# The softmax's small tiles of a fused LoRA and gated sign FFN kernel, moved from SBUF to spare PSUM columns

**Profiler page.** The page is one execution under the profiler, slowest core; times in us unless marked ns, Lnnn a source line. Parts: engine busy times, 40 slices in busy tenths (PEclk is TensorE's granted clock), DMA queues, the critical chain, the costliest instruction groups (busy, mean ns, idle before and its releaser), DMA issues.

```text
span 449.6 us, 7080 instructions
## 1 busy us (share of the span) xinstructions
PE 393.4 (88%) x2134; PEld 208.3 (46%) x2135; DVE 263.6 (59%) x443; ACT 211.7 (47%) x355; POOL 221.9 (49%) x205
## 2 busy tenths in 40 slices
PE   0879999999599999898699999888699999897794
PEld 0766666544244445454344544454344454442331
DVE  5754533477944365378934473479834475459785
ACT  1567864566334333565333524565343433562342
POOL 3360205339903990049905980069706995029522
PEclk9999999999999999999999999999999999998698
DMA  7999976316464343445463254446473244622256
GB/s 262 411 412 412 412 287 232 145 68 213 173 206 155 125 186 108 175 186 190 183 223 151 93 187 168 150 158 228 154 262 100 89 185 158 217 95 93 109 208 244
DMA packets 40942, 87.79 MB, mean 195 GB/s; under 512 B 4698, under 2 KB 5850, under 8 KB 38618
## 3 DMA queue, kind: packets, MB, share of 16 engines
q1 hardware_dynamic: 40922, 87.53, 53.3%
HBM read 53.67 MB, written 33.55 MB: 194 GB/s over the span
## 4 chain that ended last, share of the span: by engine, by line
PE 64%; issue 9%; DVE 9%; ACT 6%; DMA 5%; POOL 4%; SPq 1%; ACTq 1%; DVEq 0%
PE ps_m L810 21%; PE ps_pre L962 16%; PE ps_x_T L787 9%; PE ps_p_T L796 7%; DMA x_rows<-in_L_ffn_weight_dram 5%; PE ps_oscale L960 4%; POOL x_rows L435 4%; ACT scaled L544 3%; DVE x_rows L750 3%; DVE ps_pre L759 2%; PE ps_pre L810 2%; ACT x_T L466 1%; PE ps_pre L830 1%; PE ps_p_T L804 1%; PE ps_oscale L830 1%
## 5 line engine op out<-in xcount | busy, mean ns | idle before, releaser
L435 POOL TENSOR_TENSOR x_rows<-x_rows,bias_rows 128x512 f32<-128x512 f32 x128 | 162.5, 1301 | 42.8 <-PE ps_x_T L787 42.8
L759 DVE TENSOR_TENSOR ps_pre<-ps_pre,scaled 128x512 f32<-128x512 f32 x124 | 86.4, 697 | 142.0 <-ACT scaled L544 99.4
L962 PE MATMUL ps_pre<-m_rows,p_T 128*128 128x512 f32 x256 | 135.9, 612 | 22.5 <-DVE x_rows L750 22.2
L466 ACT ACTIVATE x_T<-ps_x_T 128x512 f32<-128x512 f32 x128 | 74.8, 596 | 130.5 <-PE ps_x_T L787 111.5
L402 POOL TENSOR_TENSOR g_full<-a_cols,in_scale_entry 128x512 f32<-128x512 f32 x32 | 42.5, 1331 | 149.4 <-DVE g_parts L621 147.9
L810 PE MATMUL ps_m<-sign_w_T,g_parts 128*128 128x512 f16 x448 | 103.7, 379 | 3.3 <-ACT scaled L544 3.3
L544 ACT ACTIVATE scaled<-ps_oscale 128x512 f32<-128x512 f32 x128 | 76.2, 596 | 31.3 <-PE ps_oscale L960 30.4
L787 PEld LDWEIGHTS ps_x_T<-ident,x_rows 128*128 128x128 f32 x512 | 60.5, 140 | 57.0 <-issue 49.9
L750 DVE TENSOR_TENSOR x_rows<-ps_pre,x_rows 128x512 f32<-128x512 f32 x124 | 83.7, 680 | 0.0
L787 PE MATMUL ps_x_T<-ident,x_rows 128*128 128x128 f32 x512 | 76.0, 275 | 0.5 <-issue 0.2
L810 PEld LDWEIGHTS ps_m<-sign_w_T,g_parts 128*128 128x128 f16 x448 | 42.4, 98 | 60.5 <-issue 17.4
(11 more groups left out here) (110 smaller groups left out, 208.7 us busy)
## 6 DMA issues: line engine op xcount, KB each, us to landing
x_rows<-in_x_dram SPq DMA_DIRECT2D x32, 1024.0 KB, 5.1
out_dram<-x_rows SPq DMA_DIRECT2D x31, 1024.0 KB, 4.2
x_rows<-in_L_ffn_weight_dram SPq DMA_DIRECT2D x16, 1024.0 KB, 11.3
a_cols<-in_L_cond_A_dram SPq DMA_DIRECT2D x1, 1024.0 KB, 6.0
m_rows<-in_L_cond_B_dram SPq DMA_DIRECT2D x1, 1024.0 KB, 8.3
bias_rows<-in_L_ffn_bias_dram SPq DMA_DIRECT2D x1, 1024.0 KB, 10.4
out_dram<-x_rows SPq DMA_DIRECT2D x4, 256.0 KB, 3.7
out_scale_stack<-p_T SPq DMA_DIRECT2D x9, 32.0 KB
```

The costliest lines, as they stand in the source:

```text
L435: nc.gpsimd.tensor_tensor(xs, xs, biasb[:, q * QW:(q + 1) * QW], ALU.add).then_inc(xbias_ok, 1)
L466: nc.scalar.activation(xT[:, u % XTB], psT[:, u % 2, :].rearrange("p (t n) -> p t n", t=T), ACT.Copy).then_inc(xT_ok, 1)
L759: V.tensor_tensor(to, pre, by, ALU.mult).then_inc(mul_done, 1)
L962: mm(psPre[:, bank(k, s)], pT[:, k.par, t, :], m[:, sl], start=True, stop=True).then_inc(pre_done, 1)
```

**Starting point.**

- median of 3 runs: 453.09 us (452.38 to 455.74)
- the profiled execution: 451.34 us, span 449.6 us, granted clock 0.986
- TensorE busy: 393.4 us (88%)
- VectorE busy: 263.6 us (59%)
- ScalarE busy: 211.7 us (47%)
- GpSimd busy: 221.9 us (49%)
- DMA: 87.79 MB, mean 195 GB/s

**Computes.**

```python
Bx  = einsum('bni,bri->bnr', x, B[adapter_ids])          # rank 16
xl  = einsum('bnr,bor->bno', Bx, A[adapter_ids])         # SCALING is 1
routing   = softmax(xl @ gate_w.T, axis=1)               # 8 experts
in_scale  = routing @ in_channel_scale
out_scale = routing @ out_channel_scale
out = xl * in_scale @ sign(weight).T * out_scale + bias
return x + out
```

**Patch.** The exponentials (`ex`), the rests (`rd`) and a second copy of the routing (`rtp`) become views of columns 96 to 191 of the bank `ps_p_T`, behind the 96 columns of the folded tiles. The softmax multiplies the exponentials by the inverse sum twice, once into `rt` in SBUF (which `p_rows` reads) and once into `rtp` in PSUM. The three casts into `routing_parts` read PSUM; the two subtractions read one operand from PSUM and one from SBUF, and write PSUM. The counts of the semaphore `chain` go from 8 to 9 a block, and the first cast now waits for the fifth.

```diff
-        ex = sb("exps", [P, T, E], F32)
...
-        rd = sb("routing_rest", [P, T, E], F32)
...
+        spare = [psA[:, T * BW + i * T * E:T * BW + (i + 1) * T * E].rearrange("p (t e) -> p t e", t=T) for i in range(3)]
+        ex, rtp, rd = spare
...
-            CH = 8
+            CH = 9
...
                 if op == "routing":
                     after(3)
-                    V.tensor_tensor(rt[:], ex[:], rs[:].unsqueeze(2).broadcast_to([P, T, E]),
-                                    ALU.mult).then_inc(chain, 1)
+
+                    V.tensor_tensor(rt[:], ex[:], rs[:].unsqueeze(2).broadcast_to([P, T, E]), ALU.mult).then_inc(chain, 1)
+                    V.tensor_tensor(rtp[:], ex[:], rs[:].unsqueeze(2).broadcast_to([P, T, E]), ALU.mult).then_inc(chain, 1)
...
                 if op == "part 0":
-                    parts(0, rt).then_inc(chain, 1)
+                    after(5)
+                    parts(0, rtp).then_inc(chain, 1)
                 if op == "rest 0":
-                    after(5)
-                    V.tensor_tensor(rd[:], rt[:], rparts[:, :, 0, 0, :], ALU.subtract).then_inc(chain, 1)
+                    after(6)
+                    V.tensor_tensor(rd[:], rtp[:], rparts[:, :, 0, 0, :], ALU.subtract).then_inc(chain, 1)
```

More of the change, by code:

```diff
@@ L714, in softmax @@
                 if op == "part 0":
-                    parts(0, rt).then_inc(chain, 1)
+                    after(5)
+                    parts(0, rtp).then_inc(chain, 1)
                 if op == "rest 0":
-                    after(5)
-                    V.tensor_tensor(rd[:], rt[:], rparts[:, :, 0, 0, :], ALU.subtract).then_inc(chain, 1)
+                    after(6)
+                    V.tensor_tensor(rd[:], rtp[:], rparts[:, :, 0, 0, :], ALU.subtract).then_inc(chain, 1)
                 if op == "part 1":
-                    after(6)
+                    after(7)
                     parts(1, rd).then_inc(chain, 1)
                 if op == "rest 1":
-                    after(7)
+                    after(8)
                     V.tensor_tensor(rd[:], rd[:], rparts[:, :, 1, 0, :], ALU.subtract).then_inc(chain, 1)
                 if op == "part 2":
-                    after(8)
+                    after(9)
                     parts(2, rd).then_inc(rp_ok, 1)
```

**Effect.** New time over old: 0.9636, so faster.

The changed kernel takes 436.97 us (median of 4 runs, 436.08 to 439.40) against 453.66 us (4 runs, 452.38 to 455.74): a ratio of 0.9636, 95% interval 0.9579 to 0.9694, or 16.7 us less. The two profiled executions differ by 13.6 us (spans of 449.6 and 436.0).

What follows compares the result with a forecast made beforehand. The prediction took TensorE to bound the kernel (393 us busy of 449.6), standing still for VectorE in some softmax steps. Four times 2.7 us, plus 0.5, less about 1: 453.1 less 10 is 443.0 us, range 439.5 to 448.0.

Steps and rivals of the forecast that it cites:

- The prediction's rival: Softmax operations: one SBUF operand or result suffices for the wait, nothing shrinks, added multiply costs 0.83 us in four blocks: 456.4 us.
- the other blocks would gain nearly nothing: Blocks with products to fill TensorE: at most a share of their single wait of about 1.2 us is gained.
- the operations would fall to about 0.2 us: VectorE's softmax operations with PSUM operands: multiply 0.19 us instead of 0.83, casts 0.21 each, rests 0.19 each.
- 2.7 us for each of the four blocks: Softmax of blocks keeping their adapter: multiply 0.45, casts 1.46, rests 0.83 us less VectorE time, nearly all coming through.
- less 1 us given back: About 1 us of the gain returns to ScalarE and to the lo-part subtraction, which still waits.
- 0.5 for the first softmax: The first softmax, ahead of the blocks, has 0.5 us on its path to gain.

**Why the prediction was right in kind and too small in size.**

**The main cause, shown.** The prediction held that VectorE's small operations of the softmax are long because they wait for access to SBUF, and that an operand in PSUM avoids the wait. So it is: operations whose operands all lie in SBUF wait for the GpSimd instruction that is then at work in SBUF, for the most part the bias add. The wait holds up the add that frees a PSUM bank, and with it TensorE. The timeline of the kernel before shows single waits end with the GpSimd instruction that they meet:

```profile
215.91 0.40 POOL L395 TENSOR_TENSOR in_scale_entry<-in_scale_scaled,upscale 128x128 f32<-128x128 f32 x1
216.03 0.34 DVE L691 CAST routing_parts<-routing_rest 128x96 bf16<-128x96 f32 x1
216.49 1.32 POOL L402 TENSOR_TENSOR g_full<-a_cols,in_scale_entry 128x512 f32<-128x512 f32 x1 [0.18 <-POOL in_scale_entry L395]
216.89 0.96 DVE L724 TENSOR_TENSOR routing_rest<-routing_rest,routing_parts 128x32 f32<-128x32 f32 x1
```

The cast ends at 216.37 us, 0.06 behind GpSimd's short instruction, and the rest at 217.85, 0.04 behind its long one. With GpSimd's bias add cut from 512 columns to one, the kernel before takes 433.7 us and the changed one 433.9: without GpSimd in the way the change is worth nothing, with it 16.7 us (453.7 to 437.0). And with the three tiles put back in SBUF, the second multiply and all the counts left as changed, it takes 465.8 us: the place alone brings the gain, and the second copy would cost 11 us without it. The prediction's rival, that one SBUF operand is enough for the wait (456.4 us), is out too: the changed kernel's first multiply still reads the inverse sum from SBUF and writes to SBUF, and takes 192 ns.

The Trainium skill, "SBUF — State Buffer", section "Who interferes with whom", says that an instruction of VectorE with two SBUF inputs contends with one of GpSimd that reads SBUF, that one with at most one SBUF input, outside the two-port modes, does not, and that the later of the two fully blocks. By that rule the multiply and the rests are freed, and the trace agrees: 827 to 192 ns, and 608 and 601 to 191. The section also says that reductions never contend on trn2; the sum over the exponentials in SBUF took 175 ns beside the same GpSimd add, so the trace agrees there too. Casts it counts among the operations that can enter a two-port mode, where their operands meet its conditions, and then contend; the casts here took 732 and 631 ns between SBUF tiles, 210 and 200 with GpSimd's bias add cut short, and 254 from PSUM beside the full one, which fits. That they run in such a mode is inferred from this; no run here shows the mode itself.

**Where the change acts: right.** The prediction said that the gain would come from the four blocks whose next entry keeps its adapter, so that TensorE has no product for `m_rows` to fill its time, that the other blocks would gain nearly nothing, and that the operations would fall to about 0.2 us. The stretch of the block with products that starts at 157.15 us in the kernel before takes 22.67 us before and after (a stretch is a block from its step 8 to its step 15, where the softmax runs). The multiplies take 192 and 190 ns, the rests 191, the casts 254 instead of the 210 expected.

**The step that failed: 2.7 us for each of the four blocks, less 1 us given back.** The prediction took four equal terms of 2.7 us, 11 us in all, added 0.5 for the first softmax, took off 1 and came to 10 us less. The four blocks gave 2.8, 3.1, 2.9 and 6.1 us, 14.8 in all, and nothing went back. The 2.7 us was a mean over all eight softmaxes, and it does not hold for the last of the four. In each block the multiply, the three casts and the two rests wait for the end of the GpSimd instruction that they happen to meet. In the block at 205 us the first cast came just between two bias adds (0.20 us) and the second met a GpSimd instruction of 0.40 us (0.34); all six took 4.35 us there. In the last block every one of the six met a bias add, of 15 that follow each other in one row of 18.40 us, and they took 0.77 + 1.34 + 1.20 + 1.20 + 0.68 + 0.69 = 5.9 us; the same with the second multiply take 1.5 us in the changed kernel, so 4.4 us went there. These rows of the kernel before show it:

```profile
403.13 18.40 POOL L435 TENSOR_TENSOR x_rows<-x_rows,bias_rows 128x512 f32<-128x512 f32 x15
...
411.70 1.34 DVE L691 CAST routing_parts<-routing 128x96 bf16<-128x96 f32 x1
...
413.70 2.07 PE L962 MATMUL ps_pre<-m_rows,p_T 128*128 128x512 f32 x2 [2.60 <-DVE x_rows L750]
...
414.28 1.20 DVE L691 CAST routing_parts<-routing_rest 128x96 bf16<-128x96 f32 x1
...
418.58 2.08 PE L962 MATMUL ps_pre<-m_rows,p_T 128*128 128x512 f32 x2 [2.38 <-DVE x_rows L750]
```

The sum should have been taken block by block, from the timeline.

**The term that was missing: TensorE's clock.** In that last block TensorE stood still for VectorE for 2.6 and 2.4 us. Its granted clock came down during the first of these waits, at about 412.9 us, to 0.50, the lower of the two levels (1.2 GHz), and stayed there until about 423.1; the product behind each wait took 2.07 and 2.08 us, where it takes 1.13 at the full clock. Stretches of the kernel before, with the granted clock third from the end:

```profile
410.00:414.00 4.00, 1.40 (x4) 0.45 (x4) 4.00 (x6) 0.97 (x2) 4.00 (x4) 0.86 0.00 1
414.00:418.00 4.00, 2.20 (x3) 0.35 (x2) 3.93 (x6) 0.60 (x1) 4.00 (x5) 0.50 0.00 0
418.00:422.00 4.00, 3.42 (x11) 2.25 (x12) 3.01 (x5) 0.03 (x1) 3.53 (x3) 0.50 0.61 226
422.00:426.00 4.00, 3.98 (x9) 1.30 (x9) 2.31 (x4) 2.73 (x5) 0.00 (x0) 0.86 0.11 40
```

In the changed kernel the clock is 1.00 from step 8 to step 15 of each of the four blocks. In a copy of the kernel before with ten extra products, whose result nobody reads, in each of two steps of that last block, VectorE's operations took as long as before, and the stretch took 17.1 us at 0.98 instead of 18.3 at 0.75, so about 1.2 us of the 6.1 is the clock's. With the 4.4 us of VectorE's operations that makes 5.6; the other 0.5 us is not assigned. Falls occur in the other three blocks without products too, but not in every execution: of their nine stretches in the kernel before and in its two copies with ten and with twenty extra products a step (which stand in the last block only), five ran at full clock and took 16.5 to 16.6 us, four at 0.91 to 0.98 and took 16.8 to 18.0. The mean granted clock of 13 executions of the kernel before, run beside the first experiments, was 0.973 to 0.982, of the changed kernel's four 0.988 to 0.998. The time goes with it: of 19 later executions of the kernel before, the one at 0.986 took 451.8 us and the one at 0.964 took 457.0. The profiled execution of before, on which the sum was built, was at 0.986 and took 451.3 us, less than each of the four timed ones. Between the profiled difference (13.6 us) and the measured one (16.7) lie 3.1 us: 1.7 of them are the stage ahead of the first softmax, which ran slower in the changed kernel's profiled execution (granted clock 0.98 against 1.00) and is a difference between executions. The other 1.4 us fits the clock, but no run isolates it.

**Smaller terms.** The first softmax gave 0.8 us and not 0.5. The 1 us that was to go back to ScalarE and to the subtraction that gives the second f16 part of `g_parts` did not go back: in the block at 205 us VectorE's six operations lost 2.8 us (4.35 to 1.53, the second multiply counted), and the stretch lost 3.1. The subtraction does wait on, as the prediction said: 1036 ns before, 1063 after.

**What stays open.** How much of the 16.7 us the clock makes up over all executions, and why a fall comes in one and not in the next: in the block at 205 us the longest wait was 2.50 us both in the execution that kept its clock and in a copy's execution that lost it.

**What to carry to other kernels.**

Where GpSimd works through SBUF without gaps, a tiny operation of VectorE between SBUF tiles costs up to a whole GpSimd operation (here 1.3 us for 0.2), so look in the timeline for short operations with long records, and move one operand of each into a free part of a PSUM bank. Move the whole chain: relieving one member hands a part of its wait to the next (with the multiply alone relieved, 0.30 of 0.64 us came back, and a block gained 0.1 us instead of 2.8 to 3.1). Size the gain block by block, and look at the granted clock where TensorE's waits are to go.

**What the runs showed of the hardware that was not expected.**

- The wait is not a cost of each operation but of each encounter, and lasts until the GpSimd instruction met is over. Two multiplies of 32 columns in a row, all in SBUF, took 837 and 1323 ns; with the multiply relieved by a PSUM operand, a cast further on took 791 instead of 631.
- GpSimd's bias add took 1301 ns in the mean before and after: beside the softmax's small operations the waiting was VectorE's. It can be the other way round. In the kernel before, one bias add took 1.72 us instead of 1.27 (from 210.51 us), while VectorE's subtraction for `g_parts`, 512 columns with two operands in SBUF, held up by the add before it, was at work until 211.10.
- Without GpSimd beside it PSUM is not the faster place: the cast of 96 columns took 210 ns from SBUF and 254 from PSUM.
- In the last block without products TensorE had stood still for 1.8 us of a wait of 2.6 when its granted clock came down to 0.50, where it stayed for some 10 us and made two products 2.07 and 2.08 us long instead of 1.13. The same block pattern kept its full clock in one execution and lost it in another.
